# A top-16 softmax mask made by a second exponential and a subtraction, with both transposed halves in one bank

### What does this kernel compute?

```python
logits = jnp.einsum('bmd,bpd->bmp', qd * scale, kd)
_, idx = lax.top_k(logits, TOPK)                      # TOPK = 16
gather = jax.vmap(lambda t, i: t[i])
k_sel = gather(k, idx)
v_sel = gather(v, idx)
attn = jax.nn.softmax(jnp.einsum('bmd,bmkd->bmk', q * scale, k_sel), axis=-1)
out = jnp.einsum('bmk,bmkd->bmd', attn, v_sel)
```

### What was edited?

The mask is no longer made on GpSimd. ScalarE takes a second exponential, of `left`, in place and with the same bias; where a score was overwritten by -3.0e38 it gives 0, elsewhere the same value as in `ex`. GpSimd subtracts it from `ex`, which leaves the sixteen largest. The subtraction of group n now stands behind the negation of group n + 1 in GpSimd's order (before, it stood ahead of it). `ex` is padded with zeros to 256 columns, both transposed halves of a group go to one PSUM bank, of which there are two, in turn, and one ScalarE copy moves both halves. The copy and the transposes stand at later places than before.

```diff
-        g = Round(nc, "topg", ["score", "neg", "exp", "mask", "norm", "turned", "kept"], NG)
+        g = Round(nc, "topg", ["score", "neg", "exp", "spare", "norm", "turned", "kept"], NG)
...
-        left, ex = sb("left", [P, RING, W, NT]), sb("ex", [P, RING, W, NT])
-        lo, hi = sb("lo", [P, 2, ROWS]), sb("hi", [KHI, 2, ROWS])
+        left, ex = sb("left", [P, RING, W, NT]), sb("ex", [P, RING, W, 2 * P])
+        turned = sb("turned", [P, 2, 2, ROWS])
...
-        ptl, pth = ps("ptl", [P, 512]), ps("pth", [P, 512])
+        pt = [ps(f"pt{k}", [P, 2, 256]) for k in range(2)]
...
                 def negate(m, n):
...
-                    pool.wait_ge(g["exp"], g.now(m, n) - RING)
+                    pool.wait_ge(g["spare"], g.now(m, n) - RING)
...
-                def mask(m, n):
-                    rows, w = groups[n][0][1], len(groups[n])
-                    pool.wait_ge(t["left2"], m * len(tiles) + W * n + w)
-                    apart(c, pool)
-                    x = left[0:rows, n % RING, 0:w, :]
-                    nc.gpsimd.tensor_scalar(x, x, BIG, None, ALU.is_equal).then_inc(g["mask"], 1)
-
                 def weigh(m, n):
                     rows, w = groups[n][0][1], len(groups[n])
-                    pool.wait_ge(g["mask"], g.now(m, n))
                     pool.wait_ge(g["exp"], g.now(m, n))
-                    x = ex[0:rows, n % RING, 0:w, :]
-                    nc.gpsimd.tensor_tensor(x, x, left[0:rows, n % RING, 0:w, :], ALU.mult).then_inc(g["norm"], 1)
+                    pool.wait_ge(g["spare"], g.now(m, n))
+                    x = ex[0:rows, n % RING, 0:w, 0:NT]
+                    nc.gpsimd.tensor_tensor(x, x, left[0:rows, n % RING, 0:w, :], ALU.subtract).then_inc(g["norm"], 1)
...
-                                ((0.8, negate), (3.05, mask), (3.6, weigh))), key=lambda x: x[0])
+                                ((0.8, negate), (4.2, weigh))), key=lambda x: x[0])
...
                 def turn(m, n):
                     pe.wait_ge(g["norm"], g.now(m, n))
-                    pe.wait_ge(g["kept"], g.now(m, n) - 1)
+                    pe.wait_ge(g["kept"], g.now(m, n) - 2)
...
-                        nc.tensor.transpose(ptl[:, a * P:a * P + rows], x[:, 0:P], c.ident[0:rows, 0:rows])
-                        last = nc.tensor.transpose(pth[0:KHI, a * P:a * P + rows], x[:, P:], c.ident[0:rows, 0:rows])
+                        for z in range(2):
+                            last = nc.tensor.transpose(pt[n % 2][:, z, a * P:a * P + rows], x[:, z * P:z * P + P], c.ident[0:rows, 0:rows])
...
-                        if STEP * n + 4.8 < T:
-                            yield STEP * n + 4.8
+                        if STEP * n + 5.3 < T:
+                            yield STEP * n + 5.3
                             turn(m, n)
...
+                def spare(m, n):
+                    act.wait_ge(t["left2"], m * len(tiles) + W * n + len(groups[n]))
+                    for a, (r0, rows) in enumerate(groups[n]):
+                        x = left[0:rows, n % RING, a, :]
+                        last = nc.scalar.activation(x, x, ACT.Exp, bias=nm[0:rows, n % RING, a:a + 1])
+                    last.then_inc(g["spare"], 1)
 
                 def keep(m, s, n):
...
-                    nc.scalar.activation(lo[:, s, r0:r0 + rows], ptl[:, 0:rows], ACT.Copy)
-                    nc.scalar.activation(hi[:, s, r0:r0 + rows], pth[0:KHI, 0:rows], ACT.Copy).then_inc(g["kept"], 1)
+                    nc.scalar.activation(turned[:, s, :, r0:r0 + rows], pt[n % 2][:, :, 0:rows], ACT.Copy).then_inc(g["kept"], 1)
                 order = sorted(((STEP * n + at_, n, f) for n in range(NG) for at_, f in
-                                ((1.5, "w"), (5.4, "k"))), key=lambda x: x[0])
+                                ((1.5, "w"), (3.1, "s"), (5.8, "k"))), key=lambda x: x[0])
```

More of the change, by code:

```diff
@@ L1312, in _ @@
                 nc.gpsimd.memset(hp[:, :], 0.0)
+                nc.gpsimd.memset(ex[:, :, :, NT:], 0.0)
             @block.vector
@@ L1474, in finish @@
                     for n in range(NG):
-                        if STEP * n + 4.8 >= T:
-                            yield STEP * n + 4.8 - T
+                        if STEP * n + 5.3 >= T:
+                            yield STEP * n + 5.3 - T
                             turn(m, n)
@@ L1482, in finish @@
                     for x in range(2):
-                        for keys, v, n in ((lo, vlo, P), (hi, vhi, KHI)):
+                        for z, v, n in ((0, vlo, P), (1, vhi, KHI)):
                             for j in range(4):
@@ L1486, in finish @@
                                 last = nc.tensor.matmul(po[32 * j:32 * j + 32, x, 0:NT], v[0:n, s, 32 * h:32 * h + 32],
-                                                        keys[0:n, s, h * NT:(h + 1) * NT], start=(n == P), stop=(n == KHI))
+                                                        turned[0:n, s, z, h * NT:(h + 1) * NT], start=(n == P), stop=(n == KHI))
                     last.then_inc(r["pv"], 1)
@@ L1509, in weights @@
                     for a, (r0, rows) in enumerate(groups[n]):
-                        last = nc.scalar.activation(ex[0:rows, n % RING, a, :], psc[n % RING][0:rows, a * NT:(a + 1) * NT], ACT.Exp,
+                        last = nc.scalar.activation(ex[0:rows, n % RING, a, 0:NT], psc[n % RING][0:rows, a * NT:(a + 1) * NT], ACT.Exp,
                                                     bias=nm[0:rows, n % RING, a:a + 1])
                     last.then_inc(g["exp"], 1)
+                def spare(m, n):
[4 more added lines that the diff above has]
+                    last.then_inc(g["spare"], 1)
                 def keep(m, s, n):
@@ L1526, in step @@
                         weights(m, n)
+                    if f == "s":
+                        spare(m, n)
                     if f == "k":
```

### Where does the old version spend its time?

The page is one execution under the profiler, slowest core; times in us unless marked ns, Lnnn a source line. Parts: engine busy times, 40 slices in busy tenths (PEclk is TensorE's granted clock), DMA queues, the critical chain, the costliest instruction groups (busy, mean ns, idle before and its releaser), DMA issues. The chain is left out here.

```text
span 13186.5 us, 222369 instructions
## 1 busy us (share of the span) xinstructions
PE 9732.2 (74%) x57147; PEld 7062.7 (54%) x57147; DVE 8510.0 (65%) x23353; ACT 6379.8 (48%) x17692; POOL 5733.6 (43%) x7208
## 2 busy tenths in 40 slices
PE   6666666666666788888888788888878888782663
PEld 3455555555555566666666555555555555671442
DVE  8788888888888566666666577777753333337613
ACT  1444554455444466666666555555543333441521
POOL 3444444444444222222222488888871111110274
PEclk9788888888888788888888899999986666785697
DMA  2000000000000000000000000000000000010133
GB/s 80 3 3 3 3 3 3 3 3 3 3 3 3 7 4 4 4 4 3 4 4 4 3 0 0 0 0 0 0 1 0 0 0 0 22 52 0 22 55 94
DMA packets 104174, 131.53 MB, mean 10 GB/s; under 512 B 15015, under 2 KB 89255, under 8 KB 103975
## 3 DMA queue, kind: packets, MB, share of 16 engines
q1 hardware_dynamic: 71255, 95.15, 2.3%
q0 software_dynamic: 30976, 24.53, 1.3%
q10 hardware_dynamic: 1872, 11.08, 0.2%
HBM read 73.34 MB, written 57.36 MB: 10 GB/s over the span
## 5 line engine op out<-in xcount | busy, mean ns | idle before, releaser
L671 DVE TENSOR_TENSOR_SCAN mam_dB<-mam_dA,mam_dB 128x1360 f32<-128x1360 f32 x512 | 1623.0, 3189 | 29.6 <-DVE mam_dB L660 29.2
L590 ACT ACTIVATE mam_dA<-mam_delta,mam_A 128x338 f32<-128x338 f32 x2048 | 1010.4, 569 | 541.8 <-PE mam_py L520 540.6
L520 PE MATMUL mam_py<-mam_dA,ident 128*128 128x338 f32 x4096 | 1267.9, 455 | 0.0
L437 POOL TENSOR_TENSOR mam_dA<-mam_dB,mam_brow 128x1014 f32<-128x1014 f32 x256 | 552.7, 2159 | 1341.9 <-DVE mam_dB L671 1306.5
L520 PEld LDWEIGHTS mam_py<-mam_dA,ident 128*128 128x128 f32 x4096 | 739.1, 190 | 322.4 <-issue 30.6
L476 PE MATMUL mam_pa<-mam_u_,mam_wdt 128*128 128x169 f32 x1024 | 335.5, 508 | 703.2 <-DVE mam_u_ L628 703.2
L922 ACT ACTIVATE atth_ex<-atth_psc,atth_mx 105x169 f32<-105x169 f32 (+1 forms) x1536 | 597.8, 397 | 476.3 <-DVE atth_mx L951 293.1
L583 ACT ACTIVATE mam_brow<-mam_pb 128x507 f32<-128x507 f32 x512 | 298.9, 584 | 1085.0 <-PE mam_pb L491 1085.0
L1510 ACT ACTIVATE top_ex<-top_psc,top_nm 128x169 f32<-128x169 f32 (+1 forms) x1408 | 494.7, 398 | 666.5 <-POOL top_nm L1385 666.5
L1587 DVE MAX8 top_m<-top_psc 128x8 f32<-128x169 f32 (+1 forms) x1408 | 413.4, 331 | 620.6 <-POOL top_ex L1399 605.4
L1392 POOL TENSOR_SCALAR top_left<-top_left 128x338 f32<-128x338 f32 (+1 forms) x768 | 763.8, 995 | 61.5 <-DVE top_left L1599 1.4
(11 more groups left out here) (433 smaller groups left out, 27679.1 us busy)
## 6 DMA issues: line engine op xcount, KB each, us to landing
tok_xo<-in_xoff SPq DMA_DIRECT2D x64, 196.0 KB, 2.4
moe_table<-gt_rows SPq DMA_DIRECT2D x13, 936.0 KB, 3.7
tok_xb<-in_xbase SPq DMA_DIRECT2D x64, 169.0 KB, 2.3
mamba_out<-mam_mo SPq DMA_DIRECT2D x128, 84.5 KB, 1.8
att_mo<-mamba_out SPq DMA_DIRECT2D x128, 84.5 KB, 1.9
moe_acc<-gt_accs SPq DMA_DIRECT2D x13, 832.0 KB, 3.7
ln_x<-moe_acc SPq DMA_DIRECT2D x13, 832.0 KB, 6.4
out<-ln_y ACTq DMA_DIRECT2D x13, 832.0 KB, 6.6
```

Source lines behind the costliest of these rows:

```text
L437: nc.gpsimd.tensor_tensor(dA[:, :, n0:n0 + n, 1:LT], dB[:, :, n0:n0 + n, 1:LT], across(brow[:, u, 0:n, :], 1, HALF), ALU.mult).then_inc(ai ...
L520: last = nc.tensor.matmul(py[:, 0:HALF, :], c.ident[:, :], dA[:, :, n_, 1:LT], start=(n_ == 0), stop=(n_ == S - 1))
L590: nc.scalar.activation(dA[:, :, n, 1:LT], delta[:, s], ACT.Exp, scale=A[:, n:n + 1]).then_inc(das["da"], 1)
L671: last = nc.vector.tensor_tensor_scan(flat(dB), flat(dA), flat(dB), 0.0, ALU.mult, ALU.add)
```

### How fast was the old version?

| | |
|---|---|
| median of three runs | 13190.53 us |
| the profiled execution's own time | 13188.31 us |
| its span | 13186.5 us |
| busy in the whole span | TensorE 9732.2, VectorE 8510.0, ScalarE 6379.8, GpSimd 5733.6 us |
| busy in the 600 us from 8500 to 9100, inside the top-16 stage | TensorE 486.62, VectorE 428.73, ScalarE 331.18, GpSimd 538.26 us |
| granted TensorE clock there | 0.99 |
| value matmuls (L1486), 8100 to 9000 | 48.5 us for the 128-key half, 48.1 us for the 41-key half, 784 instructions each |
| largest waits, 8100 to 9000 | ScalarE exponential for GpSimd's negation 254.6 us; VectorE's first MAX8 for GpSimd's weighing 233.7 us |

### Faster or slower?

Slower: a run takes 3.0% more time than it did.

The changed kernel takes 13579.78 us (median, 13578.05 to 13585.26), against 13191.01 us of the kernel before in the same comparison: a ratio of 1.0295, 95% interval 1.0277 to 1.0313. That is 389 us more, or 3.0 us for each of the 128 images. The change is slower, as forecast, but by clearly more than forecast.

The account below looks back on a forecast made before the run. A new loop through ScalarE's order was to bound the top-16 stage: 16.3 us plus TensorE's blocks, with slack about 20.1 us an image against 18.3. 128 x 1.8 = 230 us more gave 13415 us, 8 in 10 between 13250 and 13540.

Parts of the forecast that it names:

- this loop as the new bound: Top-16 stage: ScalarE's copy of group n precedes group n + 1's second exponential, which feeds subtraction, transposes and next copy; 16.3 us an image.
- The pace of the loop at the full clock: Per two-tile group: exponential pair 0.65, subtraction 0.90, transposes about 0.65, copy about 0.5, hand-overs 0.2; 2.9 us.
- the pair of second exponentials: ScalarE's exponential pair in each two-tile group's round of the loop, put at 0.65 us.
- TensorE's blocks inside the loop: TensorE's other matmuls lose 1.2, about 0.6, about 1.8 and about 0.6 us, giving 20 to 20.5 us an image.
- slack: Slack elsewhere in the top-16 stage brings the forecast of 20 to 20.5 us an image to about 20.1.
- the last round, of the small group: Small group takes 1.8 us; scores (0.8) and projections (1.9) precede its transposes where 1.55 us is free: 1.2 lost.
- TensorE's clock was left at its level of before: TensorE's times in the loop came from rows of the kernel before, projections 1.9 us; no term for a lower clock.
- The other outcome that the prediction named: TensorE's blocks fit the loop's gaps: 16.3 us an image with 1 us of friction, 13060 us; faster by over 0.2%: 0.15.

### Why was the prediction right in direction and wrong in size?

The change took the mask (about 6 us an image) off GpSimd, which set the pace of the top-16 stage, by a second exponential on ScalarE. It made the kernel 389 us slower, 13579.78 against 13191.01 us. The forecast was 13415 us, 13250 to 13540.

**The main cause is a loop through ScalarE's order.** The copy of group n's transposed halves stood ahead of the second exponential of group n + 1, and that exponential feeds the subtraction, the transposes and the next copy. So one group passed at a time. With the copy moved behind that exponential, and nothing else, the kernel took 13007.91 us: 572 us below the changed kernel and 1.4% below the kernel before. The loop costs in two ways. Its six rounds take 19.0 us an image even at the full clock, against 18.3 before, which is 97 of the 389 us; and it leaves TensorE idle so that TensorE's clock falls, which is the other 291 (both from the kernel with fillers, below). The prediction named this loop as the new bound, and that step held; the clock it left out.

**Not the layout by itself, nor GpSimd's order.** With the mask made on GpSimd again, but the padding, the wide transposes and the single copy kept, the kernel took 13207.69 us, within 0.2% of before. GpSimd sets the pace there, so this does not show what the wide transposes and the copy cost inside the loop. With the subtraction ahead of the negation again, as before the change, it took 13692.89 us, 113 us more than with the change: that part of the change helped.

**The pace of the loop at the full clock: near.** The forecast was 2.9 us for a round without other work in it. With seven matmuls that nobody reads placed ahead of the transposes of each of two groups, where TensorE idled (the fillers), the clock was 1.00 and two such rounds took 2.99 and 2.98 us. One term was low: the pair of second exponentials was put at 0.65 us, the first exponentials before the change took 170.5 / 246 = 0.69 a pair, and the second ones took 0.75 (426 ns each, against 399 for the first ones in the same kernel; both have a bias per row, and the second reads SBUF where the first reads PSUM; which property makes the difference was not tried). The Trainium skill, page "ScalarE: Activation LUTs", section "What ACT_TABLE_LOAD costs", says that a bias given by a pointer adds about 93 ns to an activation. This trace agrees roughly: an exponential of the same shape in SBUF takes 426 ns with such a bias and 346 ns without, so 80 ns.

**TensorE's blocks inside the loop: right in kind, too large.** Other matmul blocks stand ahead of the transposes in four of an image's six rounds: the value matmuls, the sum matmul with the value projection, the output and variance matmuls, and scores with the query and key projections. The forecast added 4.2 us an image for them, less 0.4 of slack, and came to 20.1 us. Round by round, from one group's second exponentials to the next group's, in us, as means of the images from 8100 to 9000 us:

| round | 0 to 1 | 1 to 2 | 2 to 3 | 3 to 4 | 4 to 5 | 5 to 0 | image |
|---|---|---|---|---|---|---|---|
| forecast | 3.5 | 4.7 | 3.5 | 2.9 | 2.9 | 3.0 | 20.5, with slack 20.1 |
| with fillers, clock 1.00 | 3.21 | 4.55 | 3.17 | 2.99 | 2.98 | 2.12 | 19.0 |
| changed kernel, clock 0.82 | 3.23 | 4.54 | 3.16 | 3.32 | 3.43 | 3.65 | 21.3 |

The largest miss at the full clock is the last round, of the small group (a single tile of 72 rows): 1.8 us for it alone and 1.2 for the scores and projections ahead of its transposes. With fillers, scores and projections took 2.30 us from start (8416.09) to those transposes (8418.39) and not 2.7, since one block starts before the other has ended. And the subtraction that the transposes need ended only at 8417.90, 1.81 us after that start, where the forecast had 1.55. So the blocks held the transposes back by less than 0.5 us, not 1.2. With the projections cut to a third (the neighbouring tokens left out) the kernel took 13400.53 us, 179 us less, and this round fell from 3.65 to 2.14 us, which shows that the blocks lie in the loop.

**The step that failed: TensorE's clock was left at its level of before.** All durations of TensorE in the forecast were taken from rows at a granted clock of 0.99. The loop leaves TensorE idle for 1.93 and 1.19 us ahead of two groups' transposes (8408.72 and 8412.15), after a stretch in which it was busy for 1.61 of 3 us, and the clock then falls to 0.50, 1.2 GHz, for 7 to 10 us in the images followed; the mean in the stage is 0.82. The four transposes go from 0.66 to 1.11 us, and the query and key projections behind them from 1.9 to 2.25 or 3.59. Both lie in the loop, so it becomes longer still: the table has 0.33 and 0.45 us more in the rounds from group 3 to 4 and 4 to 5, and 1.53 more in the last, where the projections are. With the idle time filled, the clock was 1.00 and the kernel took 13288.31 us: 291 of the 389 us go with the clock, the other 97 remain at the full one. The page "TensorE: Matmul & The Clock Gate" of the Trainium skill, section "What's actually happening", says that the slow clock is the default and that activity releases it; this trace agrees, as the clock fell where TensorE idled and stayed up where fillers kept it busy.

So 20.1 us an image was two errors that partly cancelled: 1.1 us too many for the rounds with their blocks (19.0 measured at the full clock), 2.3 us missing for the clock (291 / 128), which gives the 21.3 us of the trace. That the forecast came as near as it did was luck in this part: with the clock put right and the blocks as they were, it would have been about 22.4.

**The other outcome that the prediction named**, a faster kernel because the matmul blocks fit into the loop's gaps (16.3 us and some friction an image), was not what happened with this order. The kernel with the copy moved reaches 16.9 us an image, by another way: the loop itself is cut.

### What carries over to other kernels?

Work moved to an idle engine joins that engine's order. Before moving it, follow the chain through the engine that receives it: if a late step of one group (a copy) stands ahead of an early step of the next group, the pipeline of groups becomes a ring; three buffers and two banks did not help here. Move the early step ahead before judging the change; here one number turned 3% slower into 1.4% faster. And where a new wait leaves TensorE idle, compute its work behind that wait at both levels of the clock: here that was 291 of 389 us.

### What did the runs show of the hardware that was not expected?

- The granted clock fell and rose within one image: 1.00, then 0.52 and 0.50, then 0.84 in consecutive stretches of 3 us, after TensorE had been busy for 1.61 us of a 3 us stretch and then idled 1.93 us. In the kernel before, a stretch of 3 us with 1.99 us busy was followed by 0.96 and then by one of 0.50, but the mean of the stage was 0.99: the fall came there too, but rarely.
- More work made the kernel faster: 14 matmuls an image that nobody reads took 291 us off, as the granted clock in the stage went from 0.82 to 1.00.
- GpSimd's elementwise operation on 128x338 took 901 ns before and 837 ns with its output and one operand (the same tile) in rows of 256 columns, the multiplication in the kernel with the mask put back; only the layout and the neighbouring operations differ, and which of them does it was not tried. The subtraction took the same, 838 ns.
